# Order of the turns at the head of an attention step, and of ScalarE's last jobs in it

## What was changed

`ORDER` and TensorE's list begin a step with HT0, HT1, QST0, QST1, EKT0, EKT1, PT0, PT1 instead of PT0, EKT0, EKT1, HT0, HT1, QST0, QST1, PT1; the banks follow `ORDER`, and ScalarE reads them in the new order. At the end of ScalarE's list the keys are raised and both halves of the local queries are copied ahead of `weights(2)` and `weights(3)`; before, the keys were raised between these two, and the copies came last.

```diff
-            ORDER = [(2, "PT0"), (1, "EKT0"), (1, "EKT1"), (0, "HT0"), (0, "HT1"), (1, "QST0"), (1, "QST1"), (2, "PT1"),
+            ORDER = [(0, "HT0"), (0, "HT1"), (1, "QST0"), (1, "QST1"), (1, "EKT0"), (1, "EKT1"), (2, "PT0"), (2, "PT1"),
                      (0, "QK0"), (0, "QK1"), (1, "S0"), (1, "S1"), (1, "CTX"), (2, "PT2"), (2, "PT3"), (0, "QK2"), (0, "QK3"),
                      (0, "KT0"), (2, "O0"), (0, "KT1"), (1, "S2"), (1, "S3"), (1, "V0"), (1, "MIX"), (2, "Y0"), (2, "Y1")]
-            BY_ACT = [["HT0", "HT1", "KT0", "KT1"], ["EKT0", "EKT1", "QST0", "QST1", "V0"], ["PT0", "PT1", "PT2", "PT3", "O0"]]
+            BY_ACT = [["HT0", "HT1", "KT0", "KT1"], ["QST0", "QST1", "EKT0", "EKT1", "V0"], ["PT0", "PT1", "PT2", "PT3", "O0"]]
@@ TensorE
-                    job("PT0", turn_weights, 0)
-                    job("EKT0", turn_ek, 0)
-                    job("EKT1", turn_ek, 1)
                     job("HT0", turn_h, 0)
                     job("HT1", turn_h, 1)
                     job("QST0", turn_q, 0)
                     job("QST1", turn_q, 1)
+                    job("EKT0", turn_ek, 0)
+                    job("EKT1", turn_ek, 1)
+                    job("PT0", turn_weights, 0)
                     job("PT1", turn_weights, 1)
@@ ScalarE, head of a step
-                    if old is not None:
-                        weights_turned(0)
-                    if now is not None:
-                        ek_turned(0)
-                        ek_turned(1)
                     if new is not None:
                         h_out(0)
                         h_out(1)
                     if now is not None:
                         q_turned(0)
                         q_turned(1)
+                        ek_turned(0)
+                        ek_turned(1)
                     if old is not None:
+                        weights_turned(0)
                         weights_turned(1)
@@ ScalarE, tail of a step
                         q_exp(3)
-                    if now is not None:
-                        weights(2)
                     if new is not None:
                         keys_raised(0)
                         keys_raised(1)
+                        q0_out(0)
+                        q0_out(1)
                     if now is not None:
+                        weights(2)
                         weights(3)
                         values_out()
-                    if new is not None:
-                        q0_out(0)
-                        q0_out(1)
```

## What the kernel has to compute

```python
h = layer_norm(x, norm1_g, norm1_b)
q = h @ Wq.T
kv = h @ Wkv.T                       # keys and values are the same projection
lout = local_attn(lq, lk, lv)        # head 0: softmax(q k^T) v over 3 windows of 32
def linear_attn(q, k, v):            # heads 1 to 7
    d = q.shape[-1]
    qs = jax.nn.softmax(q, axis=-1) * d ** (-0.5)
    ks = jax.nn.softmax(k, axis=-2)
    ctx = jnp.einsum('bhnd,bhne->bhde', ks, v)
    return jnp.einsum('bhnd,bhde->bhne', qs, ctx)
y = attn.transpose(0, 2, 1, 3).reshape(b, n, c) @ Wproj.T + bproj
x = x + y
```

## The kernel as it stood

| | before |
|---|---|
| time, median of 3 runs | 824.04 us (823.12 to 828.54) |
| profiled execution, its own time | 824.25 us |
| span of the profile | 822.4 us |
| mean granted TensorE clock | 0.947 |
| TensorE matmul busy (PE) | 721.0 us (88%) |
| VectorE busy (DVE) | 588.3 us (72%) |
| ScalarE busy (ACT) | 474.1 us (58%) |
| GpSimd busy (POOL) | 429.8 us (52%) |

### One profiled run, no edit

How to read it: one execution, slowest core, us unless ns; L and a number is a source line. 1 busy time by engine, 2 the same in 40 slices (tenths; PEclk the granted TensorE clock), 3 DMA queues, 4 the chain that set the end, 5 groups by cost and what they waited for, 6 DMA issues and landing times.

```text
span 822.4 us, 19643 instructions
## 1 busy us (share of the span) xinstructions
PE 721.0 (88%) x5127; PEld 606.5 (74%) x5127; DVE 588.3 (72%) x1937; ACT 474.1 (58%) x1270; POOL 429.8 (52%) x486
## 2 busy tenths in 40 slices
PE   3899999377888888777999999999989999999992
PEld 1333343177778878766888898999989999999992
DVE  4689898757888878647677776646535656688885
ACT  4445442156777677654666545676665555566661
POOL 1111111025555566656377776777777764466663
PEclk9999999788989899989899999999999999999996
DMA  7211210210000000000211112333323422456664
GB/s 214 96 53 51 81 47 0 95 43 2 1 2 2 1 1 2 1 1 1 77 47 53 53 53 73 102 85 83 86 73 92 109 79 67 114 154 173 178 186 131
DMA packets 55940, 56.77 MB, mean 69 GB/s; under 512 B 10132, under 2 KB 47524, under 8 KB 55460
## 3 DMA queue, kind: packets, MB, share of 16 engines
q1 hardware_dynamic: 46272, 37.82, 16.6%
q0 software_dynamic: 8448, 17.45, 6.3%
q10 hardware_dynamic: 1124, 0.34, 0.2%
HBM read 32.89 MB, written 22.69 MB: 68 GB/s over the span
## 4 chain that ended last, share of the span: by engine, by line
PE 55%; DVE 12%; ACT 7%; issue 4%; DMA 1%; POOL 1%; DVEq 0%; SPq 0%; ACTq 0%; POOLq 0%
PE bank L1497 10%; PE bank L1469 5%; PE bank L1482 5%; PE bank L1471 5%; PE bank L1470 5%; PE bank L744 3%; PE bank L1807 2%; PE bank L791 2%; PE bank L1454 2%; PE bank L1763 2%; PE bank L818 2%; PE bank L777 2%; PE bank L798 2%; ACT sm L938 1%; PE bank L737 1%
## 5 line engine op out<-in xcount | busy, mean ns | idle before, releaser
L1400 POOL DMA_INDIRECT mixed<-yt,sidx x136 | 131.8, 969 | 86.0 <-ACT yt L1555 51.7
L1497 PE MATMUL bank<-w2T,hmt 128*128 (+1 forms) x816 | 114.1, 276 | 0.0
L556 DVE TENSOR_TENSOR res<-bank,norm 128x512 f32<-128x512 f32 x144 | 91.6, 684 | 17.8 <-PE bank L359 14.5
L1497 PEld LDWEIGHTS bank<-w2T,hmt 128*128 128x128 f32 (+1 forms) x816 | 102.4, 192 | 0.1
L1574 DVE TENSOR_TENSOR hm<-bank,sl 128x342 f32<-128x342 f32 x136 | 69.9, 514 | 37.2 <-ACT sl L1522 33.3
L1568 DVE TENSOR_TENSOR xl<-bank,xh 128x128 fp32r<-128x128 f32 x136 | 39.4, 290 | 66.2 <-ACT xh L1517 64.0
L452 POOL TENSOR_TENSOR redu<-redu_full,redu 32x512 fp32r<-32x512 f32 x16 | 20.5, 1279 | 109.3 <-ACT redu L424 109.3
L1251 POOL DMA_INDIRECT xs<-hx,didx x64 | 62.1, 970 | 24.8 <-issue 18.6
L1522 ACT ACTIVATE sl<-bank 128x342 f32<-128x342 f32 x136 | 62.1, 457 | 16.7 <-PE bank L1471 6.0
L359 PE MATMUL bank<-redu,w_taps 128*128 128x512 f32 x144 | 66.4, 508 | 4.5 <-DVE res L556 3.4
L359 PEld LDWEIGHTS bank<-redu,w_taps 128*128 128x128 f32 x144 | 26.4, 194 | 58.8 <-DVE res L556 36.1
(11 more groups left out here) (284 smaller groups left out, 1990.6 us busy)
## 6 DMA issues: line engine op xcount, KB each, us to landing
xg<-xs SPq DMA_DIRECT2D x136, 65.0 KB
res<-mixed SPq DMA_DIRECT2D x14, 512.0 KB, 4.3
xcm<-in_x_by_channel SPq DMA_DIRECT2D x8, 512.0 KB, 4.9
tok<-in_x SPq DMA_DIRECT2D x8, 512.0 KB, 4.1
out<-tok SPq DMA_DIRECT2D x14, 256.0 KB
mixed<-yt,sidx POOLq DMA_INDIRECT x136
w2T<-in_L_ffn_w SPq DMA_DIRECT2D x1, 1536.0 KB, 6.5
raw<-in_L_ffn_w SPq DMA_DIRECT2D x1, 1368.0 KB, 6.0
```

The costliest lines, as they stand in the source:

```text
L556: dve.tensor_tensor(prod[t].rearrange("p (h w) -> p h w", w=SIDE), tapb[g % TB][:, :].rearrange("p (h w) -> p h w", w=SIDE), norm[s][:, 16 ...
L1400: pool.indirect_dma_start(mixed, bass.IndirectOffsetOnAxis(sidx[n % RY][:, :], 0), yt[n % RY][:, :], None).then_inc(scattered[n % RS], 16)
L1497: ins = pe.matmul(y_bank(n)[:, 0:P], hmt[n % 2][0:m, k, :], w2T[0:m, c], start=(k == 0), stop=(k == len(HT) - 1))
```

## Timing with the edit

Change in run time: +1.5%.

| | before | after |
|---|---|---|
| time, median | 825.03 us (823.12 to 828.54) | 837.17 us (834.7 to 840.9) |
| profiled execution, its own time | 824.25 us | 837.13 us |
| span of the profile | 822.4 us | 835.3 us |
| mean granted TensorE clock | 0.947 | 0.947 |

The ratio after to before is 1.0146, with a 95% interval of 1.0094 to 1.0198: the changed kernel is slower by about 12 us. The median of before has one run more here than in the table ahead of the prediction.

What follows compares the result with a forecast made beforehand. Only the seam between steps was taken to count: late norm, then turns, make a step about 23.2 us against 22.4 us. Six seams at 0.9 us cost 5.4 us, about 0.5 comes back: 829.0 us, range 823.0 to 835.0.

Steps and rivals of the forecast that it cites:

- The early result half: Seam, second result half (L818): its bank is free about 2.6 us earlier, so it takes 1.1 us instead of 2.08 us.
- The wait: Head of the next step: second input turn can't start before 264.3 us, awaiting VectorE's norm, estimated 0.65 us later; TensorE idles nearly 4 us.
- The way to a faster kernel that the prediction left open: VectorE's norm ready earlier: each seam keeps 0.8 us of the early result half, time 818 us; faster by over 1% 0.07.
- the clock behind the wait: Turns from the second input turn to the first product: some 3 us at full clock, plus 0.5 to 1 us for lower clock.
- the step before: Attention stage before the change: steps of 21.8 to 23.0 us, mean 22.4 us, set against about 23.2 us after.
- the sum: Loss over the seams with a normed input: 6 x 0.9 = 5.4 us.
- the number of seams: Attention stage: six seams have a normed input, each counted at 0.9 us.
- what the last stretch gives back: Seams without a normed input, at the stage's end: they give back about 0.5 us.

## Looking back

### Why the direction was right and the size wrong

The main cause of the 12 us: the new order puts first, in each step, the turn of the normed input, which is the operand that VectorE makes last. TensorE waits 3.91 us for it in one piece, and all the short turns of the seam come behind it, many of them at half clock: 28 stand between the start of the second input turn and the step's first product, where 16 stood before. From the end of the norm to that first product it takes 4.74 us in the mean of the five steady steps, where the old order took 3.34 us (2.80 to 4.14), and the norm itself ends 0.25 us later: that is the 1.65 us that a step lost in the mean (22.21 to 23.86 us). With the norm made a step earlier and moved behind the adds of the result, at the same work, the changed kernel took 815.67 us and not 837.17 us, less than the 825.36 us of the kernel before. This shows that the place of the norm holds the changed kernel up; it doesn't measure the 12 us, since the move also frees VectorE's adds and since the old order was not run with it.

- **The early result half was sized right.** The prediction said that the second result half would start about 2.6 us earlier and take 1.1 us. It started 2.5 us earlier in the step (13.17 us behind the first product, not 15.65 us) and took 1.16 us after a wait of 0.30 us, where it had waited 2.77 us and taken 2.08 us. That gave nothing to the step, since TensorE only came to the next wait sooner: with the end of ScalarE's list reordered and the old order of turns, the kernel took 825.77 us, ratio 1.0004 (0.9981 to 1.0027).
- **The wait was named rightly.** The prediction said that the input turn would wait for VectorE's norm with about 4 us of idle time ahead. It was 3.91 us. It also put the norm 0.65 us later, which was too much: measured from the first product of a step it ends at 19.11 us instead of 18.87 us, so 0.24 us later. The way to a faster kernel that the prediction left open, a norm that is ready earlier by itself, did not come about.
- **Mis-sized: the clock behind the wait.** The prediction added 0.5 to 1 us for the lower clock behind the long wait, and took a step for 23.2 us. It was 23.87 us. The clock was 0.50 for the 2.1 us from the second input turn on and 0.62 in the next 1.4 us. With the wait filled by 28 transposes whose results nobody reads the clock stayed at 1.00, the way from norm to product took 3.24 us instead of 4.76 us, a step 22.35 us, and the kernel 827.91 us. So the clock was worth 1.52 us in each step. In the kernel before, the same kind of filling, 22 transposes in its 2.77 us wait, gave 0.69 us a step (22.21 to 21.52 us): there, in the shorter steps, nearly all of the 3.3 us at 0.51 fell while VectorE was still making the norm, and cost little.
- **Mis-sized: the step before.** The prediction compared with a mean of 22.4 us, from two steps of 23.02 and 21.77 us. Over five steps the mean is 22.21 us. From 23.2 and 22.4 us the difference would be 0.8 us a seam, though the sum took 0.9 us; it was 1.65 us in the steady steps, 8.27 us for the five, where the sum had 4.5 us.
- **Wrong: the number of seams.** The prediction counted six seams with a normed input. There are seven, and the two in the filling of the pipeline, which the prediction didn't look at by themselves, lost 2.67 and 2.16 us, 4.83 us together. The input turn waited 5.06 us for the norm in the first of them and 6.40 us in the second, and from the end of the norm to the first product it took 4.44 and 4.63 us, where it had taken 2.15 and 2.66 us. The seven lost 13.10 us where 5.4 us had been predicted; the steady steps and the two of the filling have about equal parts in the difference.
- **Small: what the last stretch gives back.** The prediction said 0.5 us, and it was 1.11 us. The sum 13.10 - 1.11 = 12.0 us agrees with the measured loss of 12.1 us; the forecast 5.4 - 0.5 = 4.9 us was too small by 7 us. The kernel took 837.17 us where 829.0 us had been forecast and the range ended at 835.0 us, and the largest chance, 0.60, had gone to a change of less than 1%.

The new head carries the loss, and the tail adds to it. The new order of turns alone, with the end of ScalarE's list as before, took 831.39 us, ratio 1.0071 (1.0042 to 1.0101). There the late result half, which waits for the copy of the local queries, still fills most of the wait for the norm. The tail moves this half ahead of the wait, so that the idle time becomes one piece. With both kernels' waits filled by such transposes, the changed kernel took 22.35 us a step and the kernel before 21.52 us: 0.83 of the 1.66 us are the order at equal clock (0.24 us by the later norm, and 0.59 us by 3.24 us from norm to product where the old order, filled, took 2.65 us), and the other half is clock. The whole kernels were then 827.91 and 818.10 us, 9.8 us apart instead of 12.1 us; their profiled executions differ by 6.7 us in the attention stage, where it had been 12.0 us. They don't settle how much of the whole loss is clock.

On the clock, the Trainium skill ("TensorE: Matmul & The Clock Gate", section "What's actually happening") says that TensorE's default is the lower clock and that activity lifts it. The traces agree, with 0.50 after the wait and 1.00 in the same seam once the wait was filled. Its section "HAM oscillation — how this bites in real kernels" tells of a matmul kernel whose wait for data, long enough to bring the lower clock back, recurs in each pass of its loop, so that every pass starts at that clock. The changed kernel's trace agrees in that the fall came in each of its five steady steps, which took 23.82 to 23.89 us; but it came with the second input turn, not with the first.

What stays open: the way in which the clock's share divides among single waits, as no run changed only the length of one wait; and whether the old order, given the norm a step earlier and behind the adds, would be as fast as the 815.67 us of the new one.

### What to carry to other kernels

Before turns are reordered at the head of a software-pipelined step, list when each operand is ready and put the jobs whose operands are ready first; work that could fill the wait for a late one is lost if it is put behind it. If the late job should go first, make its operand earlier, and look also at what else its producer holds up: with the norm made a step earlier the changed kernel took 826.19 us, and with the norm also moved behind the adds that free banks, 815.67 us. An early release is worth nothing when the engine only reaches its next wait sooner, and where that makes one long idle piece, the clock takes a second toll on the path.

### What the runs showed of the hardware that was not expected

The clock doesn't follow from one wait alone. In the changed kernel with the norm made a step earlier and behind the adds, a wait of 1.99 to 2.01 us stood in each of five steps. In four of them the clock stayed at 1.00 in the whole step; in the fifth it fell to 0.57 behind the same wait, and that step took 21.84 us instead of 20.2 us (stretch, us, busy, then clock as the third number from the end; the last line is a row of the timeline):

```profile
261.35:281.52 20.17, 17.80 (x157) 15.95 (x156) 18.25 (x55) 15.70 (x51) 13.77 (x19) 1.00 0.01 1
281.52:303.36 21.84, 19.46 (x157) 17.53 (x156) 19.24 (x57) 16.18 (x51) 15.43 (x21) 0.92 0.01 2
299.30:303.30 4.00, 3.80 (x20) 3.75 (x21) 3.33 (x11) 1.97 (x4) 3.00 (x4) 0.57 0.01 4
299.50 1.09 PE L783 MATMUL bank<-cst,qs 128*128 128x128 f32 x4 [1.99 <-POOL qs L1015]
```

With the norm only a step earlier, in its old place of VectorE's list, the clock didn't follow the waits either: a wait of 2.01 us and two more of 0.63 and 0.84 us left the clock at 1.00 in the first steady step (first line), and in a later one a wait of 2.01 us and two of 0.36 and 0.38 us were followed by more than 5 us at 0.50, into the first products:

```profile
200.23:222.00 21.77, 17.99 (x158) 15.99 (x156) 16.64 (x50) 16.37 (x51) 7.93 (x10) 1.00 0.01 2
...
260.90:263.47 2.57, 0.56 (x6) 0.35 (x4) 2.20 (x8) 2.25 (x6) 2.38 (x4) 1.00 0.00 0
263.47:265.60 2.13, 1.77 (x12) 1.37 (x12) 2.10 (x8) 1.41 (x3) 0.00 (x0) 0.76 0.00 0
265.60:268.20 2.60, 2.22 (x9) 1.66 (x10) 2.53 (x11) 0.92 (x3) 1.08 (x1) 0.50 0.00 0
268.20:271.40 3.20, 3.20 (x9) 2.50 (x8) 1.25 (x2) 1.03 (x3) 3.20 (x6) 0.50 0.00 0
271.40:273.00 1.60, 1.60 (x12) 1.59 (x11) 0.65 (x2) 0.38 (x1) 1.60 (x5) 1.00 0.00 0
```

So a wait of about 2 us didn't decide by its length whether the clock fell; what did is open. And the fall can come after the work has begun again: in the changed kernel the first input turn behind 3.91 us of idle time took 0.63 us for four, as at full clock, and the second 1.09 us.

Transposes without use paid for themselves: 22 of them ahead of the late result half, 2.56 us of work in seven of the steps, took the kernel before from 825.36 to 818.10 us.
